# A decoder layer with routed experts: eight fetch buffers, x2 added in the slots, and blank rows written a tile ahead

**Trace summary.** The page is one execution under the profiler, slowest core; times in us unless marked ns, Lnnn a source line. Parts: engine busy times, 40 slices in busy tenths (PEclk is TensorE's granted clock), DMA queues, the critical chain, the costliest instruction groups (busy, mean ns, idle before and its releaser), DMA issues.

```text
span 438.0 us, 11435 instructions
## 1 busy us (share of the span) xinstructions
PE 351.6 (80%) x3383; PEld 278.4 (64%) x3383; DVE 230.8 (53%) x803; ACT 195.7 (45%) x489; POOL 145.8 (33%) x237
## 2 busy tenths in 40 slices
PE   3367799999999999999999886963098888894893
PEld 3355488787687687778778765632076666673682
DVE  4023356656656755765765766454134454543373
ACT  1123565664565565555555555430044444442142
POOL 7001022342342343243243335233114444444142
PEclk9889999999999999999999999865579999998698
DMA  7446554655666676675775343011434454442782
GB/s 229 109 92 117 102 90 89 139 117 138 174 130 136 167 135 137 163 149 122 170 154 87 97 96 74 13 38 36 135 84 123 121 144 124 128 130 81 224 281 72
DMA packets 145759, 54.13 MB, mean 124 GB/s; under 512 B 107232, under 2 KB 140512, under 8 KB 145728
## 3 DMA queue, kind: packets, MB, share of 16 engines
q1 hardware_dynamic: 128688, 35.49, 38.3%
q10 hardware_dynamic: 13632, 8.92, 6.4%
q0 software_dynamic: 3408, 9.34, 6.0%
HBM read 29.68 MB, written 21.94 MB: 118 GB/s over the span
## 4 chain that ended last, share of the span: by engine, by line
PE 36%; issue 19%; DVE 13%; DMA 12%; POOL 9%; SPq 5%; ACT 3%; DVEq 1%; POOLq 0%; ACTq 0%
DMA xg<-xs 6%; PE W L459 4%; PE K L482 4%; POOL xs L926 4%; PE K L485 3%; PE U L419 3%; POOL rstd L900 2%; PE U L664 2%; PE W L664 2%; PE K L426 2%; PE Y L439 2%; DVE ex L978 2%; POOL rstdx L900 2%; DMA dqk<-qks 2%; PE S L495 2%
## 5 line engine op out<-in xcount | busy, mean ns | idle before, releaser
L900 POOL TENSOR_TENSOR rstd<-ve,neg_half 128x1 f32<-128x1 f32 x48 | 30.0, 624 | 143.3 <-DVE ve L1012 117.8
L958 POOL DMA_INDIRECT yd<-yg,to x39 | 37.4, 959 | 55.7 <-DVE to L1194 54.5
L426 PE MATMUL K<-xT_in,wqkv_sb 128*128 128x128 f32 x256 | 38.1, 294 | 8.8 <-DMA wqkv_sb<-wqkv_dram 6.7
L426 PEld LDWEIGHTS K<-xT_in,wqkv_sb 128*128 128x128 f32 x256 | 33.0, 200 | 13.8 <-issue 10.9
L926 POOL DMA_INDIRECT xs<-x_pair,place x32 | 32.2, 1005 | 27.5 <-DVE place L1064 20.2
L439 PE MATMUL Y<-k_blk,q_pairs 128*32 128x128 f32 x512 | 34.3, 417 | 8.0 <-DMA k_blk<-dqk 5.9
L419 PE MATMUL U<-ex,v 128*17 128x128 f32 x512 | 25.9, 285 | 12.3 <-DVE ex L978 12.1
L978 DVE TENSOR_SCALAR ex<-ex,ex_top 128x512 f32<-128x512 f32 x64 | 29.3, 480 | 5.4 <-ACT ex L726 5.4
L439 PEld LDWEIGHTS Y<-k_blk,q_pairs 128*32 128x32 f32 x512 | 21.6, 126 | 15.1 <-ACT q_pairs L714 6.4
L1067 DVE BATCH_NORM_STATS2 stx<-X 128x6 f32<-128x256 f32 x16 | 6.9, 433 | 43.1 <-PE X L575 43.1
L419 PEld LDWEIGHTS U<-ex,v 128*17 128x17 f32 x512 | 13.9, 101 | 21.3 <-DVE ex L978 12.5
(11 more groups left out here) (203 smaller groups left out, 876.2 us busy)
## 6 DMA issues: line engine op xcount, KB each, us to landing
xg<-xs SPq DMA_DIRECT2D x39, 129.0 KB, 2.3
dqk<-qks ACTq DMA_DIRECT2D x16, 256.0 KB, 3.9
yy<-yd SPq DMA_DIRECT2D x16, 256.0 KB, 3.7
xT_in<-xT_dram SPq DMA_DIRECT2D x16, 128.0 KB, 2.1
x_in<-x_dram SPq DMA_DIRECT2D x16, 128.0 KB, 2.3
ctxT_in<-ctxT_dram SPq DMA_DIRECT2D x16, 128.0 KB
dv<-vs ACTq DMA_DIRECT2D x16, 128.0 KB, 3.0
q_heads<-dqk SPq DMA_DIRECT2D x64, 32.0 KB, 2.0
```

Of the source, the lines that this page charges most:

```text
L426: ins = nc.tensor.matmul(K[:, P * m:P * m + P], wqkv_sb[:, c, P * m:P * m + P], xT_in[:, c], start=(c == 0), stop=(c == KC - 1))
L900: return nc.gpsimd.tensor_tensor(o, i, neg_half[:], ALU.pow)
L958: nc.gpsimd.indirect_dma_start(out=yd.rearrange("n p d -> (n p) d"), out_offset=bass.IndirectOffsetOnAxis(ap=to[b][:], axis=0), in_=yg[b][ ...
```

**Starting point.**

- median of 3 runs: 440.59 us (438.55 to 441.5)
- the profiled execution: 439.92 us, span 438.0 us
- busy: PE, DVE, ACT, POOL: 351.6, 230.8, 195.7, 145.8 us
- tile pipeline up to the last scatter's issue: 0 to 309.6 us
- slots (first transpose to last y): 317.5 to 400.9 us
- last pass (first `yy` load to the end): 404.2 to 438.0 us
- PE idle before the slots' transposes into T and into Y, until a fetch landed: 13.1 and 3.3 us, 8.7 of it before the first
- median from issue to landing: `xg` fetch, `xs` scatter, `yd` scatter: 2.3, 3.6, 2.8 us
- ScalarE at the end of the last pass: from one output tile to the next: 1.04 us

**Task.**

```python
x = layernorm(x + self_attention(x))                    # 16 heads of 16
x = layernorm(x + cross_attention(x, ctx, mask))        # this is x2 in the kernel
scores = x @ router_w                                   # 8 experts
w, idx = top_k(softmax(scores), 2); w = w / sum(w)
y = sum over k of w[k] * down[idx[k]](silu(gate[idx[k]](x)) * up[idx[k]](x))
x = layernorm(x + y)
```

**Patch.** The slots' fetches rotate through eight buffers (`NX`) instead of six; the results `yg` stay at six, and the output tiles `o_sb` of the last pass go from six to four (`NO`). In a slot VectorE now computes y * weight + x2 in place of y * weight; the weight loses its factor one half, the sum of both expert rows is then twice the old sum, and the epsilon of the last normalisation is multiplied by 4. The copy of each tile's x2 (`x2_all`), its transfers and its product in the last pass are gone. The blank rows are placed by the counts before the last tile: each expert gets 256 blank rows in place of 128, all on the SP queue, and the last tile's scatters wait for them.

```diff
+NX = 8
 NB = 6
+NO = 4
 def clear_rest(engine, e):
-    row = engine.value_load(rest[0:1, e:e + 1], min_val=0, max_val=(E - 1) * REGION * P + B * P)
-    engine.dma_start(xs.rearrange("n p d -> (n p) d")[bass.ds(row, P)], blank[:, e]).then_inc(rest_kept, 16)
+    row = engine.value_load(rest[0:1, e:e + 1], min_val=0, max_val=(E - 1) * REGION * P + (B - 1) * P)
+    engine.dma_start(xs.rearrange("n p d -> (n p) d")[bass.ds(row, 2 * P)].rearrange("(r p) d -> p r d", p=P),
+                     blank[:, e].unsqueeze(1).to_broadcast([P, 2, DW])).then_inc(rest_kept, 16)
 # SP, tile loop
-    if tE is not None:
-        sp.wait_ge(x2_done, tE + 1)
-        sp.dma_start(x2_all[:, bass.ds(tE, 1)].rearrange("p o d -> p (o d)"), x2
-                     ).then_inc(x2_kept, 16)
 # SP, after the tile loop
     sp.wait_ge(n_step, 1)
-    for e in range(0, E, 2):
+    for e in range(E):
         clear_rest(sp, e)
     sp.wait_ge(n_slots, 1)
-    sp.wait_ge(rest_kept, 16 * E)
 def fetch(s):
-    b = s % NB
-    if s >= NB:
-        sp.wait_ge(xgT_done, s - NB + 1)
-        sp.wait_ge(y_out, s - NB + 1)
+    b = s % NX
+    if s >= NX:
+        sp.wait_ge(y_out, s - NX + 1)
 # TensorE, tile loop, ahead of the ranks of a tile
+    if isinstance(tE, int) and tE == B - 2:
+        for k in range(TOP):
+            nc.tensor.matmul(S2[:, E:2 * E], ones_b[:], seen[:, k], start=(k == 0),
+                             stop=(k == TOP - 1))
 # TensorE, last pass
-    pe.wait_ge(x2_kept, 16 * B)
-    nc.tensor.matmul(sum_banks[b][:, 0:D], ident[:], x2_all[:, t], start=True, stop=False)
     for k in range(TOP):
-        ins = nc.tensor.matmul(sum_banks[b][:, 0:D], ident[:], yy[n][:, k], start=False,
+        ins = nc.tensor.matmul(sum_banks[b][:, 0:D], ident[:], yy[n][:, k], start=(k == 0),
                                stop=(k == TOP - 1))
 # ScalarE
-    for e in range(1, E, 2):
-        clear_rest(act, e)
 # GpSimd, tile loop
-    nc.gpsimd.tensor_scalar(den[:], second[:], 1.0, 2.0, ALU.add, ALU.mult).then_inc(w_step, 1)
+    nc.gpsimd.tensor_scalar(den[:], second[:], 1.0, None, ALU.add).then_inc(w_step, 1)
+    if isinstance(tE, int) and tE == B - 1:
+        pool.wait_ge(rest_kept, 16 * E)
 # VectorE, tile loop
+    if isinstance(tE, int) and tE == B - 2:
+        nc.vector.tensor_tensor(rest[:], S2[0:1, E:2 * E], base_f[0:1], ALU.add).then_inc(n_step, 1)
-        dve.wait_ge(x2_kept, 16 * tD)
 # VectorE, after the tile loop
-    nc.vector.tensor_tensor(rest[:], S3[0:1, 0:E], base_f[0:1], ALU.add).then_inc(n_step, 1)
 # VectorE, slots
-    nc.vector.tensor_scalar(yg[s % NB][:], y_banks[b][:, 0:D], xg[s % NB][:, D + 1:DW], None, ALU.mult
-                            ).then_inc(y_out, 1)
+    g = xg[s % NX]
+    nc.vector.scalar_tensor_tensor(yg[s % NB][:], y_banks[b][:, 0:D], g[:, D + 1:DW], g[:, 0:D],
+                                   ALU.mult, ALU.add).then_inc(y_out, 1)
 # VectorE, last pass
-    nc.vector.tensor_scalar(ve3[b][:], mv3[b][:, 1:2], EPS, None, ALU.add).then_inc(ln3_step, 1)
+    nc.vector.tensor_scalar(ve3[b][:], mv3[b][:, 1:2], TOP ** 2 * EPS, None, ALU.add).then_inc(ln3_step, 1)
```

More of the change, by code:

```diff
@@ L162, in decoder_layer @@
         x2T = sb("x2T", [P, KC, P])
-        x2_all = sb("x2_all", [P, B, D])
         r_top = sb("r_top", [P, 8])
@@ L187, in decoder_layer @@
         rest = sb("rest", [1, E], I32)
-        xg = [sb(f"xg{i}", [P, DW]) for i in range(NB)]
+        xg = [sb(f"xg{i}", [P, DW]) for i in range(NX)]
         xgT = [sb(f"xgT{i}", [P, KC, P]) for i in range(2)]
@@ L202, in decoder_layer @@
         rstd3 = [sb(f"rstd3{i}", [P, 1]) for i in range(2)]
-        o_sb = [sb(f"o_sb{i}", [P, D]) for i in range(NB)]
+        o_sb = [sb(f"o_sb{i}", [P, D]) for i in range(NO)]
         T = bank("T")
@@ L219, in decoder_layer @@
         xT_loaded, ctxT_loaded, x_loaded = (sem(n) for n in ("xT_loaded", "ctxT_loaded", "x_loaded"))
-        qk_kept, v_kept, a_kept, x2_kept, spare_kept = (sem(n) for n in (
-            "qk_kept", "v_kept", "a_kept", "x2_kept", "spare_kept"))
+        qk_kept, v_kept, a_kept, spare_kept = (sem(n) for n in (
+            "qk_kept", "v_kept", "a_kept", "spare_kept"))
         q_loaded, k_loaded, v_loaded, attn_loaded, q_paired = (sem(n) for n in (
@@ L224, in decoder_layer @@
         sorted_x = sems("sorted_x", TOP)
-        xg_loaded, y_kept = sems("xg_loaded", NB), sems("y_kept", NB)
-        stored = sems("stored", NB)
+        xg_loaded, y_kept = sems("xg_loaded", NX), sems("y_kept", NB)
+        stored = sems("stored", NO)
         c_fill, c_ident, c_iota, c_ones, c_before, c_seen, c_spare, c_U = (
@@ L401, in _ @@
                 sp.dma_start(yy[t % NB][:], pair[t]).then_inc(xg_loaded[t % NB], 16)
-            for b in range(NB):
-                sp.wait_ge(stored[b], 16 * len(range(b, B, NB)))
+            for b in range(NO):
+                sp.wait_ge(stored[b], 16 * len(range(b, B, NO)))
         @block.tensor
@@ L649, in slot_x @@
                 b = s % 2
-                pe.wait_ge(xg_loaded[s % NB], 16 * (s // NB) + 16)
+                pe.wait_ge(xg_loaded[s % NX], 16 * (s // NX) + 16)
                 if s >= 2:
@@ L653, in slot_x @@
                 for c in range(KC):
-                    ins = nc.tensor.transpose(xgT_banks[b][:, P * c:P * c + P], xg[s % NB][:, P * c:P * c + P], ident[:])
+                    ins = nc.tensor.transpose(xgT_banks[b][:, P * c:P * c + P], xg[s % NX][:, P * c:P * c + P], ident[:])
                 ins.then_inc(xgT_done, 1)
@@ L697, in _ @@
             pe.wait_ge(y_out, SLOTS)
-            pe.wait_ge(x2_kept, 16 * B)
             for t in range(B):
                 b, n = t % NF, t % NB
-                pe.wait_ge(xg_loaded[n], 16 * (len(range(n, SLOTS, NB)) + t // NB) + 16)
+                pe.wait_ge(xg_loaded[n], 16 * (len(range(n, SLOTS, NX)) + t // NB) + 16)
                 if t >= NF:
                     pe.wait_ge(o_done, t - NF + 1)
-                nc.tensor.matmul(sum_banks[b][:, 0:D], ident[:], x2_all[:, t], start=True, stop=False)
                 for k in range(TOP):
-                    ins = nc.tensor.matmul(sum_banks[b][:, 0:D], ident[:], yy[n][:, k], start=False,
+                    ins = nc.tensor.matmul(sum_banks[b][:, 0:D], ident[:], yy[n][:, k], start=(k == 0),
                                            stop=(k == TOP - 1))
@@ L822, in _ @@
                 step(*tiles(j))
-            act.wait_ge(n_step, 1)
-            act.wait_ge(c_spare, 1)
-            for e in range(1, E, 2):
-                clear_rest(act, e)
             def slot_x(s):
@@ L858, in _ @@
             for t in range(B):
-                b, n = t % 2, t % NB
+                b, n = t % 2, t % NO
                 act.wait_ge(off_done, t + 1)
-                if t >= NB:
-                    act.wait_ge(stored[n], 16 * (t // NB))
+                if t >= NO:
+                    act.wait_ge(stored[n], 16 * (t // NO))
                 nc.scalar.activation(o_sb[n][:], sum_banks[t % NF][:, 0:D], ACT.Identity, scale=rstd3[b][:],
@@ L1190, in slot_mid @@
                 b = s % 2
-                dve.wait_ge(xg_loaded[s % NB], 16 * (s // NB) + 16)
+                dve.wait_ge(xg_loaded[s % NX], 16 * (s // NX) + 16)
                 if s >= NB:
                     dve.wait_ge(y_kept[s % NB], 16 * (s // NB))
-                nc.vector.tensor_copy(to[s % NB][:], xg[s % NB][:, D:D + 1].bitcast(I32)).then_inc(to_done, 1)
+                nc.vector.tensor_copy(to[s % NB][:], xg[s % NX][:, D:D + 1].bitcast(I32)).then_inc(to_done, 1)
                 dve.wait_ge(th_done, s + 1)
```

**After the run.** Run time went down by 5.0%.

The kernel went from 440.32 us to 418.3 us (medians), a ratio of 0.9504 with a 95% interval of 0.9457 to 0.9552: 22 us faster. The forecast was 424.5 us, between 418 and 431.

The account below looks back on a forecast made before the run. The prediction took the kernel as bound by 16 us tile-loop rounds up to 280 us, with gains only in three later stretches. 440.6 - 11.6 - 3.2 - 1.5 + 0.3 = 424.6 us; it predicted 424.5 us, between 418 and 431.

Parts of the forecast that it names:

- The slots: Sixth to thirty-ninth slot: with eight buffers fetches start two slots earlier, steps fall from 2.07 to 1.72 us, 11.6 us saved.
- slow steps that have no fetch behind them: In the slots: allowance for steps not slowed by a fetch, giving 1.72 us a step though unwaited steps lie 1.63 apart.
- No second limit behind the buffers: In the slots, the feared slower case: six output buffers waiting for scatters keep 2.07 us a step, near 445 us; slower 0.02.
- Start of the slots: Before the first fetch: blank rows written one tile ahead no longer hold it, the last scatter's landing rules; 1.5 us saved.
- two small operations in the tile before last: In the tile before last: two small added operations were expected to cost 0.3 us.
- The last pass: Last pass: without the x2 product a tile takes about 1.1 us in place of 1.30, saving 3.2 us over 16 tiles.
- The change hardly acts: Up to 280 us: the pipelined tile loop with its 16 us rounds was expected to stay almost unaffected.

**Why the prediction was right in kind and short by 6 us.**

The main cause of the gain is the lead of the fetches: with eight fetch buffers alone and nothing else of the change, the kernel took 426.11 us (ratio 0.9672 to the kernel before), 14 of the 22 us. With six buffers TensorE waited for fetched rows about every third slot and a slot's step took 2.07 us; with eight it never waits after the second slot, and a step takes 1.625 us, TensorE's own work for a slot (transposes 0.22, gate and up products 0.87, down product 0.43, transpose of the hidden rows 0.11). The fetch itself got no faster (a median of 2.3 us to landing before, 2.2 after). The Trainium skill, "DMA: Bandwidth & Descriptors", section "Rules for kernel authors", has this as a rule: issue early and wait late, so that the fixed cost of a transfer overlaps; this trace agrees, with the same landing time and no wait left.

Step by step:

- **The slots: right cause, gain too small.** 11.6 us was forecast, from 2.07 to 1.72 us a step. Measured: 14.8 us, from 2.07 to 1.625. The step that failed is the allowance for "slow steps that have no fetch behind them": such steps did not remain. The kernel before had steps of 1.7 to 2.2 us whose transposes' own row named no wait; with eight buffers alone all of these were gone, every step from the fourth slot on being 1.62 or 1.63 us. Three of them were waits that show only in the row of the transposes' weight load, 0.18 to 0.39 us each (at 342.78, 372.57 and 394.68 us). In all the weight loads waited 15 times for a fetch, the first time, 0.7 us, at the second slot:

```profile
...
PEld T L654 <- DMA xg<-xs: 6.8, 7, 1.8
...
PEld Y L654 <- DMA xg<-xs: 6.0, 8, 1.3
...
```

  (us in total, times, longest.) Against 1.625 us each, the 14 of the 33 steps that end at such a wait took 10.5 us more and the other 19 took 4.3 us more. These 19 lie one or two steps behind a wait, so the excess is taken for its after-effect; that follows from their place and from its going with the waits, and it was not traced step by step. The shortest step in the old trace, 1.63 us between two undisturbed slots, was the right price.
- **No second limit behind the buffers: right.** The six result buffers, which wait for their scatters, were the feared next limit at 2.07 us a step. They hold nothing up at 1.625 us: after the change VectorE waits for no scatter between 326 and 378 us. VectorE's new operation takes 477 ns against 478 for the old one.
- **Start of the slots: right mechanism, half the size.** 1.5 us was forecast for blank rows written ahead; with them put back to their old place, the rest of the change kept, the kernel took 421.5 us in place of 418.3, and the stretch from the last x2 to the first slot went from 12.8 back to 15.96 us: 3.1 us. The blank rows landed early enough: GpSimd's scatters of the last tile started 0.91 us after their last input, against 0.82 before. The 1.5 us priced only that the first fetch no longer waits for blank rows; they landed 1.9 us after the last scatter (314.51 and 312.59 us). The other half is the scatter's own landing: it took 4.0 us while blank rows were being written, and 2.5 us after the change, when they had landed; with the blank rows back in their old place it took 4.0 us again. What the prediction didn't see either is that this gain leans on another part of the change. With the copies of x2 left on the SP queue, the early blank rows alone made the kernel slower (443.46 us, ratio 1.0118): SP reached them only after the last copy, and the scatter waited 9.32 us for them. The 0.3 us charged for two small operations in the tile before last did not show: from the first product of the ranks there to the placement it took 0.55 us, against 0.48 before.
- **The last pass: the size fits by luck, as two errors cancel.** 3.2 us was forecast, 3.0 measured. With x2 added in the slots alone and six output buffers kept, the pass takes 28.5 us in place of 33.8: 5.3 us. Of these, 3.6 us come from the fifteen steps from one output tile to the next, 1.04 us on average in place of 1.28; 1.5 us, which the prediction left out, from the stretch ahead of the first output tile. There TensorE, idle for 6.7 us before its first product, had a granted clock of 0.50 (its 1.2 GHz level) from 404 to 411 us, and the x2 product of the first two tiles took 1.19 and 0.85 us, not 0.43. The four output buffers then give about 2 us back: ScalarE waited six times, 4.5 us in all, for a store to land, and a step took 1.20 us, not the 1.1 of the forecast. The change with six output buffers took 416.44 us, its last pass 28.8 us; the difference of 1.9 us to the change as made lies within the intervals, the waits that vanish are in the traces.
- **"The change hardly acts" in the tile loop: a miss of about 1 us.** The loop's rounds got 0.1 us shorter, and did so where x2's copies were gone (15.97 us a round, against 16.07 with eight fetch buffers alone or early blank rows alone). Before, VectorE waited for the earlier copy, long landed, ahead of writing x2; it sat idle 0.27 us after its last input, and 0.17 us where the copies and that wait were gone. The wait was not taken out by itself, so that it alone costs the 0.1 us is not shown. The line of each round in VectorE's timeline, before the change:

```profile
...
179.49 0.42 DVE L1098 TENSOR_SCALAR x_pair<-r,mv,rstd 128x256 f32<-128x256 f32 x1 [0.27 <-POOL rstd L900]
...
```

and after:

```profile
...
179.94 0.41 DVE L1094 TENSOR_SCALAR x_pair<-r,mv,rstd 128x256 f32<-128x256 f32 x1 [0.17 <-POOL rstd L893]
...
```

The parts measured one by one come near the whole: 440 us times (1 - 0.9672) is 14.4 us for the fetch buffers, times (1 - 0.9873) is 5.6 us for x2, then 421.5 - 418.3 = 3.2 us for the blank rows, less 418.3 - 416.44 = 1.9 us for the four output buffers, 21.3 us in all against the measured 22. The last two are differences of medians; by the ratios to the kernel before (0.9594 and 0.9488 against 0.9504) they are 4.0 and 0.7 us, and the sum 23.3. Each part is uncertain by 2 to 3 us, so the sum only shows that no large part is missing.

**What to carry to other kernels.**

When an engine waits for a transfer at every n-th step, read the loop that releases the buffer (result, issue, landing, late step) and divide it by the steps that it lets through; when further buffers bring that below the engine's own step, most of the wait goes, and the steps that are only longer than the shortest one go with it. Leave room for transfers that land late: here the division gave 5.9 / 4 = 1.48 us for seven buffers, the step measured 1.72 with them and 1.625, no wait left, with eight. Price such a stretch at its shortest undisturbed step, not at an average. Before a transfer is moved earlier in a kernel, look at what its issuing engine has to do first in its program: a wait further up holds it back, however early its data is ready (here 1.2% lost instead of a gain); look also at what it no longer runs beside (the scatter landed in 2.5 us in place of 4.0); and before buffers are taken from one ring to pay for another, read what that ring's transfers need to land under the new pace.

**What the runs showed of the hardware.**

The tile loop's length differs between executions, and most of that goes with TensorE's granted clock. The last tile's x2 came between 298.5 us (early blank rows alone) and 303.2 us (the whole change). In the first 60 us the clock granted was 0.94 in the profile of the kernel before and in that with the early blank rows alone, and 0.89 in the other six; in the last rounds, 255 to 301 us, as the pipeline over the tiles drains, it was between 0.79 and 0.86, and 0.86 in the fastest. Two executions with the same code in this loop show it: in both TensorE had stood idle for 2.08 us before 273.4 us and then ran at a granted clock of 0.50, its 1.2 GHz level; in the whole change that lasted until about 279.8 us and the round took 16.55 us, in the variant with six output buffers until about 276.8 us and the round took 15.24. These 4.6 us between the extremes are more than some parts of this change are worth, so those were read from stretches between two marks of the same trace.
